# One maximum and one subtraction over all score banks, and ScalarE's exponentials and side work at other steps

### What is the reference?

```python
# x: (4, 128, 128, 32) float32
for _ in range(2):                       # two Haar levels
    w = _dwt2(cur); hps.append(w[..., C:]); cur = w[..., :C]
cur = cur + 0.25 * _axial_mhsa(cur, lp_p)
for l in (1, 0):                         # coarse level (32x32), then fine (64x64)
    mixed = einsum('gd,bhwdc->bhwgc', mix_ws[l], hp_g)     # 3 bands
    cur = _idwt2(concat([cur, hp + gain * _axial_mhsa(mixed, hp_p)]))
# _axial_mhsa, along the columns and then along the rows, 4 heads of 32:
X = _layernorm(x, g, b); Q, K, V = X @ wq + bq, X @ wk + bk, X @ wv + bv
A = softmax(einsum(Q, K) * 32**-0.5); x = (A @ V) @ wp + bp
# then, along the first axis: moving average as trend, and rfft of the rest,
# a (64 x 64) complex matrix per channel over the modes, irfft; trend + filtered
```

### What does the change do?

For fine units VectorE takes one maximum and one subtraction over all four banks, where it took two of each over two banks; the semaphore counts follow. ScalarE takes the exponentials of unit n-1, not n, in step n. TensorE's product of spectral group 0 moves from step 1 to 0, and ScalarE's copies of both spectral groups move from the head of steps 1 and 2 into steps 0 and 1, ahead of the logarithm. In steps where a token copy follows, ScalarE copies the transposed weights with one instruction over both banks, and with two in the others, as before. The tables move side work: first weights from steps 0 and 1 to 1 and 2, band mixing by one step, the coarse bands from steps 6, 7, 8 to 6, 8, 10, their first terms from step 9 to 11, 13, 15, and the mirrored weights of VectorE from steps 17, 19, 21 to 29, 31, 33.

```diff
-BAND_MIX_STEPS = {1: 1, 2: 16}
+BAND_MIX_STEPS = {1: 2, 2: 17}
-QUARTER_STEPS = {16: 0, 17: 1, 18: 2, 19: 3}
+COARSE_WORK_STEPS = {6: 0, 8: 1, 10: 2}
+COARSE_TERM_STEPS = {11: 0, 13: 1, 15: 2}
+QUARTER_STEPS = {18: 0, 19: 1, 20: 2, 21: 3}
-COARSE_MIX_STEPS = {10: (0, 1), 11: (0, 2), 12: (1, 1), 13: (1, 2), 14: (2, 1), 15: (2, 2)}
+COARSE_MIX_STEPS = {12: (0, 1), 13: (0, 2), 14: (1, 1), 15: (1, 2), 16: (2, 1), 17: (2, 2)}
-SPECTRAL_STEPS = {1: 0, 2: 1}
-FIRST_WEIGHT_STEPS = {0: (0, 1), 1: (2, 3)}
+SPECTRAL_STEPS = {0: 0, 2: 1}
+SPECTRAL_COPY_STEPS = {0: 0, 1: 1}
+FIRST_WEIGHT_STEPS = {1: (0, 1), 2: (2, 3)}
-MIRROR_STEPS = {17: 1, 19: 2, 21: 3}
+MIRROR_STEPS = {29: 1, 31: 2, 33: 3}
...
-                if seg.fine:
-
-                    for half in range(2):
-                        slots = slice(2 * half, 2 * half + 2)
-                        nc.vector.tensor_reduce(most[:, slots], src[:, slots], AX.X, ALU.max).then_inc(s_max, 1)
-                        dve.wait_ge(s_max, 2 * u + half + 1)
-                        if u >= 2 and half == 0:
-                            dve.wait_ge(s_pt, u - 1)
-                        nc.vector.tensor_tensor(dst[:, slots], src[:, slots], wide[:, slots], ALU.subtract).then_inc(s_sub, 1)
-                else:
-                    nc.vector.tensor_reduce(most, src, AX.X, ALU.max).then_inc(s_max, 2)
...
+                nc.vector.tensor_reduce(most, src, AX.X, ALU.max).then_inc(s_max, 1)
+                dve.wait_ge(s_max, u + 1)
+                if u >= 2:
+                    dve.wait_ge(s_pt, u - 1)
+                nc.vector.tensor_tensor(dst, src, wide, ALU.subtract).then_inc(s_sub, 1)
...
-                if n == min(FIRST_WEIGHT_STEPS) - 1:
+                if n == 0:
                     center_weights(HIGH)
...
-                coarse_work(n - COARSE_STEP)
+                if n in COARSE_WORK_STEPS:
+                    coarse_work(COARSE_WORK_STEPS[n])
...
-                act.wait_ge(s_sub, 2 * u + 2)
+                act.wait_ge(s_sub, u + 1)
                 nc.scalar.activation(part, part, ACT.Exp).then_inc(s_exp, 1)
...
+                to = prob_t[:, u % 2, 0:size].rearrange("p (k upper q) -> p upper k q", upper=2, q=HALF)
+                src = ps_turned(u)[:, 0:2, 0:size // 2].rearrange("p upper (k q) -> p upper k q", q=HALF)
+                if pair_at(u + 2, TOKENS) is not None:
+                    copy(to, src).then_inc(s_ptc, 2)
+                    return
                 for upper in range(2):
-                    copy(prob_t[:, u % 2, 0:size].rearrange("p (k upper q) -> p upper k q", upper=2, q=HALF)[:, upper],
-                         ps_turned(u)[:, upper, 0:size // 2].rearrange("p (k q) -> p k q", q=HALF)).then_inc(s_ptc, 1)
+                    copy(to[:, upper], src[:, upper]).then_inc(s_ptc, 1)
...
+                if n in SPECTRAL_COPY_STEPS:
+                    copy_spectral(SPECTRAL_COPY_STEPS[n])
                 if pair_at(n, SCALE) is not None:
                     deviations(pair_at(n, SCALE))
-                if segment_of(n):
-                    exponentials(n)
+                if segment_of(n - 1):
+                    exponentials(n - 1)
...
-                if n == COARSE_STEP + 3:
-                    act.wait_ge(s_cbands, 1)
-                    copy(mixed_coarse[:, 0], bands_coarse[:, 0], 0.25).then_inc(s_cmixed, 1)
-                    for g in range(BANDS):
-                        first_terms(bands_coarse[:, 1], mixed_coarse[:, 1 + g], 1, g).then_inc(s_cmix0, 1)
+                if n in COARSE_TERM_STEPS:
+                    g = COARSE_TERM_STEPS[n]
...
+                    first_terms(bands_coarse[:, 1], mixed_coarse[:, 1 + g], 1, g).then_inc(s_cmix0, 1)
...
             for n in range(-4, STEPS):
-                if n in SPECTRAL_STEPS:
-                    copy_spectral(SPECTRAL_STEPS[n])
                 unit_step(n)
...
             copy_attended(STEPS - 3)
+            exponentials(STEPS - 1)
...
-                    pe.wait_ge(s_sub, 2 * u)
+                    pe.wait_ge(s_sub, u)
```

More of the change, by code:

```diff
@@ L1115, in copy_attended, with copy_spectral @@
                          ps_u.rearrange("p (w h q) -> p h w q", h=HEADS, q=seg.queries)).then_inc(s_uc, 1)
+            def copy_spectral(g):
+                act.wait_ge(s_spec, g + 1)
+                copy(spectral[:, 4 * g:4 * g + 4].rearrange("p c t -> p (c t)"), ps_spectral(g)).then_inc(s_firstspec, 1)
             def deviations(p):
@@ L1148, in unit_step @@
                         first_terms(high[:, 0], mixed_fine[:, g], 0, g).then_inc(s_bandmix0, 1)
-                if n == COARSE_STEP + 3:
-                    act.wait_ge(s_cbands, 1)
-                    copy(mixed_coarse[:, 0], bands_coarse[:, 0], 0.25).then_inc(s_cmixed, 1)
-                    for g in range(BANDS):
-                        first_terms(bands_coarse[:, 1], mixed_coarse[:, 1 + g], 1, g).then_inc(s_cmix0, 1)
+                if n in COARSE_TERM_STEPS:
+                    g = COARSE_TERM_STEPS[n]
+                    if g == 0:
+                        act.wait_ge(s_cbands, 1)
+                        copy(mixed_coarse[:, 0], bands_coarse[:, 0], 0.25).then_inc(s_cmixed, 1)
+                    first_terms(bands_coarse[:, 1], mixed_coarse[:, 1 + g], 1, g).then_inc(s_cmix0, 1)
                 if n in LATE_WEIGHT_STEPS:
@@ L1162, in unit_step @@
                     copy(own, own, 0.25).then_inc(s_cscaled, 1)
-            def copy_spectral(g):
-                act.wait_ge(s_spec, g + 1)
-                copy(spectral[:, 4 * g:4 * g + 4].rearrange("p c t -> p (c t)"), ps_spectral(g)).then_inc(s_firstspec, 1)
             for n in range(-4, STEPS):
-                if n in SPECTRAL_STEPS:
-                    copy_spectral(SPECTRAL_STEPS[n])
                 unit_step(n)
@@ L1309, in transposed_weights @@
                 elif u == STEPS - 1:
-                    pe.wait_ge(s_sub, 2 * STEPS)
+                    pe.wait_ge(s_sub, STEPS)
                 elif u >= 2:
```

### What does the profiler show before the change?

How to read it: one execution, slowest core, us unless ns; L and a number is a source line. 1 busy time by engine, 2 the same in 40 slices (tenths; PEclk the granted TensorE clock), 3 DMA queues, 4 the chain that set the end, 5 groups by cost and what they waited for, 6 DMA issues and landing times.

```text
span 295.3 us, 11524 instructions; the slowest of 8 cores (291.4 to 295.3 us)
## 1 busy us (share of the span) xinstructions
PE 258.0 (87%) x4680; PEld 225.7 (76%) x4680; DVE 231.3 (78%) x428; ACT 190.5 (64%) x408; POOL 146.2 (50%) x230
## 2 busy tenths in 40 slices
PE   0777869989769999999999999999999999988883
PEld 0667758877658878898898877889898888777872
DVE  1898736989996998797768879748787899994762
ACT  2943564676765786856766778876678876757221
POOL 4372522557343556565464554646556585523231
PEclk9995966979988999999999999999999999999999
DMA  7970000072110110101111222122212321222203
GB/s 140 212 130 2 2 2 2 0 144 34 16 20 0 22 20 13 19 9 22 20 18 17 48 41 48 42 49 45 45 48 55 70 36 23 36 37 57 43 21 144
DMA packets 36960, 12.96 MB, mean 44 GB/s; under 512 B 32075, under 2 KB 34635, under 8 KB 36908
## 3 DMA queue, kind: packets, MB, share of 16 engines
q1 hardware_dynamic: 36620, 12.19, 20.8%
q10 hardware_dynamic: 288, 0.03, 0.1%
HBM read 6.71 MB, written 4.19 MB: 37 GB/s over the span
## 4 chain that ended last, share of the span: by engine, by line
PE 30%; DVE 15%; issue 3%; ACT 3%; DMA 1%; SPq 1%; POOL 0%; POOLq 0%
PE ps_pair L1273 6%; PE ps_out L1362 6%; PE ps_score L1299 6%; PE ps_pair L1343 6%; DVE row_max L797 5%; DVE prob L801 4%; PE ps_out L1317 2%; DVE by_head L831 2%; ACT prob L1091 2%; PE ps_score L1425 1%; DVE x_var L819 1%; PE ps_pair L1257 1%; ACT u_t L991 1%; DVE att_coarse L876 1%; PE ps_score L1230 1%
## 5 line engine op out<-in xcount | busy, mean ns | idle before, releaser
L1273 PE MATMUL ps_pair<-z_t,w_score 128*128 128x128 f32 x384 | 59.1, 301 | 8.7 <-ACT u_t L991 8.0
L1299 PEld LDWEIGHTS ps_score<-z_t,q_t 32*128 32x128 f32 (+1 forms) x1664 | 48.8, 183 | 19.6 <-issue 19.1
L797 DVE TENSOR_REDUCE row_max<-ps_score 128x8 f32<-128x512 f32 x72 | 49.1, 682 | 15.6 <-PE ps_score L1299 15.6
L991 ACT ACTIVATE prob_t<-ps_out 128x512 f32<-128x512 f32 (+1 forms) x94 | 45.7, 539 | 23.8 <-PE ps_out L1317 23.6
L1273 PEld LDWEIGHTS ps_pair<-z_t,w_score 128*128 128x128 f32 x384 | 50.1, 204 | 13.0 <-issue 10.6
L1299 PE MATMUL ps_score<-z_t,q_t 32*128 32x64 f32 (+2 forms) x1664 | 54.8, 272 | 4.9 <-ACT mode_dft L991 2.8
L1362 PE MATMUL ps_out<-w_out,u_t 128*128 128x132 f32 x384 | 53.3, 284 | 1.6 <-ACT prob_t L991 0.8
L801 DVE TENSOR_TENSOR prob<-ps_score,row_max 128x512 f32<-128x512 f32 x72 | 49.8, 692 | 5.5 <-PE ps_out L1317 3.1
L1362 PEld LDWEIGHTS ps_out<-w_out,u_t 128*128 128x128 f32 x384 | 49.1, 198 | 2.0 <-ACT u_t L991 1.0
L1091 ACT ACTIVATE prob<-prob 128x1024 f32<-128x1024 f32 (+1 forms) x48 | 45.1, 940 | 7.7 <-DVE prob L801 6.4
L676 POOL TENSOR_TENSOR head_pairs<-by_head 128x256 f32<-128x256 f32 x47 | 37.7, 802 | 13.3 <-DVE by_head L831 13.1
(11 more groups left out here) (112 smaller groups left out, 309.2 us busy)
## 6 DMA issues: line engine op xcount, KB each, us to landing
x_rows<-in_x SPq DMA_DIRECT2D x8, 256.0 KB, 6.8
fine<-out_ring SPq DMA_DIRECT2D x48, 32.0 KB, 2.0
x_in<-fine SPq DMA_DIRECT2D x24, 64.0 KB, 2.6
out<-row_diffs SPq DMA_DIRECT2D x4, 256.0 KB, 3.2
x_rows<-fine_out SPq DMA_DIRECT2D x12, 64.0 KB, 2.5
fine_out<-out_ring SPq DMA_DIRECT2D x44, 16.0 KB, 1.5
coarse_rows<-low SPq DMA_DIRECT2D x4, 128.0 KB, 3.5
x_rows<-high SPq DMA_DIRECT2D x2, 256.0 KB, 4.2
```

The lines of the kernel that those rows point to most:

```text
L797: nc.vector.tensor_reduce(most[:, slots], src[:, slots], AX.X, ALU.max).then_inc(s_max, 1)
L991: copy = lambda out, src, scale=1.0: nc.scalar.activation(out, src, ACT.Copy, scale=scale)
L1273: last = mm(out, w_score[:, g.weights, head], tokens, start=True, stop=True)
L1299: last = mm(ps_score[rows, s, to:to + g.length], q_t[chans, u % 2, asking], z_t[chans, p % 2, keys], start=True, stop=True)
```

### What were the times without the change?

| | |
|---|---|
| time, median of 3 runs | 296.99 us (296.12 to 297.73) |
| profiled execution: its own time | 297.12 us |
| its span on the slowest core, from the page | 295.3 us |
| spans of the 8 cores | 291.4 to 295.3 us |
| PE (TensorE) busy | 258.0 us (87%) |
| DVE (VectorE) busy | 231.3 us (78%) |
| ACT (ScalarE) busy | 190.5 us (64%) |
| POOL (GpSimd) busy | 146.2 us (50%) |
| L797 maximum, 128x512, x72 | 49.1 us, 682 ns each |
| L801 subtraction, 128x512, x72 | 49.8 us, 692 ns each |
| L1091 exponentials, x48 | 45.1 us, 940 ns each |

### What did the forecast say?

VectorE was taken to pace part of the span and TensorE the rest. Terms 3 + 1.6 + 1.5 + 2 + 0.5 - 0.6 = 8.0 us took 296.99 to about 289.0, said as 289.8 us for overlap, range 285.5 to 294.5 us.

### What happened to the run time?

The edit saved 2.9% of the run time.

The changed kernel takes 288.1 us (median of 4 runs, 287.56 to 289.44) against 296.81 us for the kernel before on the same chip. The ratio is 0.9711 (95% interval 0.9666 to 0.9756), so 8.6 us less (7.2 to 9.9). The profiled execution took 288.49 us, with a span of 286.6 us on its slowest core against 295.3 us.

What follows compares the result with a forecast made beforehand.

Steps and rivals of the forecast that it cites:

- the two large terms: VectorE's merged maximum and subtraction in fine units, 3 + 1.6 + 1.5 us, and the earlier spectral copies, about 2 us.
- the spectral term: Start-up: copying the second spectral group in step 1, ahead of side work, frees about 2 us of TensorE's 3.0 us wait.
- the early part of the VectorE term: Stretch 60:120: some 11 fine units paced by VectorE pass their saving to the end, 3 us.
- The merged maximum and subtraction: All 36 fine units: two fixed parts fall away, about 0.27 us a unit, near 10 us of VectorE's busy time.
- where TensorE is full: Stretch 150:180: only TensorE's short waits for ScalarE's u_t can shrink, about 1.5 us.
- the late stage: Stretch 240:270: 6 fine units paced by VectorE pass their saving to the end, 1.6 us.
- The later exponential: Stretch 17:120: not waiting for the subtraction just issued relieves part of TensorE's 5.4 us wait for u_t, 0.5 us gained.
- the strongest counter-case: 36 fine units: exponential needed ahead of the transposes, new 0.35 us wait each, 12.6 us, giving 301 us; slower 0.05.
- spread coarse work: Side work of the coarse bands, spread over more steps: counted as nothing.
- The mirrored weights: VectorE's side work moved into a stage with fuller engines: gives back perhaps 0.6 us.

### Why was the prediction right, and which of its steps missed?

The forecast was 289.8 us, 8.0 us less before a small discount for overlap; measured were 288.1 us, 8.6 us less. The direction held, and so did the two large terms as causes; their sizes and one sign did not. That the sum came so near is partly luck: the spectral term was about 2 us too small and the forecast knew nothing of a loss of 2.7 us in the middle of the kernel, while the early part of the VectorE term and the exponential were too large.

**Main cause.** Two parts of the change account for it, each shown alone on the chip. The kernel before with nothing but one maximum and one subtraction for each fine unit took 292.52 us against 297.02 us (ratio 0.9863, 4.1 us by the ratio). The kernel before with nothing but the new start-up order (first spectral product and both copies earlier, weights and band mixing later) took 292.83 us (ratio 0.9878, 3.6 us). Together that is 7.7 of 8.6 us. Each was also put back alone into the changed kernel, which cost 7.0 us for the two halves and 4.3 us for the start-up order. Those add up to more than the whole, so the parts are not independent, and what goes with that on record is the clock: its mean was under 0.98 on 109 of 120 cores in the runs of the kernel before, on 26 of 32 with the merged pair alone, on 17 of 32 with the start-up alone, and on 6 of 32 with the whole change.

**The merged maximum and subtraction, forecast 6.1 us (3 in the early stage that VectorE paces, 1.6 in the late one, 1.5 where TensorE is full).** The mechanism was right: one instruction of 1024 elements takes 1217 or 1224 ns against 682 or 692 ns for 512, so two fixed costs fall away, 0.31 us a unit where 0.27 us was forecast. In the late stage, units 42 to 47, it brought 1.3 us for five units, which is the forecast's 0.27 us each. Where TensorE is full (units 12 to 42) it brought 1.6 to 1.8 us, as forecast. The early stage was oversized: 3 us were forecast for eleven units, which are units 5 to 17, and with the halves put back units 4 to 12 took 1.5 us more and units 12 to 20 0.5 us, which the 1.6 us above already hold. The total came out at 4.1 us alone, 4.9 us by the unit starts of cores at the full clock, and 7.0 us when the halves were put back into the changed kernel. Of the 7.0 us the part over 4.9 goes with cores that ran at a lower mean clock: in one execution four cores at 0.963 to 0.969 had spans of 292.5 to 295.1 us, the other four 285.9 to 288.1 us. Why more cores fall with the halves in place is open.

**The spectral copy, forecast 2 us.** This term was mis-sized most, at half of what it measured or less. It counted TensorE's 3.0 us wait and nothing behind it. The changed kernel with the old start-up put back was 4.3 us slower, and the new start-up alone was 3.6 us faster. On cores that kept the full clock the old order costs 3.5 us in units 0 to 4 (23.23 against 19.77 us). Behind the stall of 2.94 us some cores also fell: on one, the granted clock of the next 10 us was 0.51, which is the 1.2 GHz level almost throughout, and 32 score matmuls took 1.98 us, while another core with the same stall stayed at 1.00 and took 1.12 us for them. In the kernel before all eight cores needed 26.4 us or more for units 0 to 4; after the change the median was 19.8 us. The Trainium skill, "TensorE: Matmul & The Clock Gate", section "Part 1: The HAM clock gate", says that a hardware monitor halves the engine's clock by how busy it was of late, and that the same kernel differs from run to run in it; the traces agree, 0.51 and 1.00 on two cores of one execution. The measured 3.6 to 4.3 us are more than the stall itself: the forecast should have added the chance of a low clock on any of eight cores, of which the slowest counts. The stall is not the only thing ahead of that fall, as one core of the changed kernel, where it is gone, had a clock of 0.59 in the same ten microseconds, and four cores with the merged pair alone, which keeps the stall, had 1.00.

**The later exponential, forecast 0.5 us gained.** The sign was wrong. TensorE's wait for u_t fell as forecast, but the strongest counter-case named in the prediction (the transposes now wait for the exponential, because the variance's logarithm still stands ahead of it) came true at a small size: it was priced at 0.35 us in each of 36 units, 12.6 us (which makes 301.6 us and not 301), and measured 5.2 us of waiting. Without the later exponential the changed kernel waits 6.6 us for u_t and none for the exponential; with it 2.2 us and 5.2 us. By the unit starts at the full clock it costs up to 1.8 us. In time there is no difference that can be measured: 288.45 us without it (ratio 0.9684, against 0.9711 with it, intervals overlapping). In the profiled executions the clock made up for it: without the later exponential five of eight cores were at 0.83 in the stretch 80:90 and took about 1.4 us longer for units 12 to 20, with it none.

**The side work, forecast 0 for the spread coarse work and 0.6 us given back by the mirrored weights.** The mirrored weights do cost 0.4 us where they now stand, and the whole of the moved side work comes to 0.1 us between unit 0 and 47 at the full clock (225.4 against 225.5 us). With the old tables put back the kernel took 290.15 us (ratio 0.9765 against 0.9711), an overlap that leaves open whether the spreading saves a microsecond by keeping clocks up. That it has to do with the clock is seen: in 80:90 seven of eight cores were under the full clock with the old tables and none with the new, and the old tables are also there in the two kernels with one part of the change alone, where seven and eight of eight were under it. In the kernel before, which has them too, only three were, so the tables don't decide it by themselves.

**What the forecast left out.** From unit 12 to 42 the changed kernel is 2.7 us longer than before by the shortest of the eight cores (142.5 against 139.8 us), though VectorE has less to do. With the merged pair alone this stretch takes 138.0 us, so the rest of the change costs 4.5 us in it. With the old side work put back the stretch takes 140.8 us, so the moved side work is 1.7 us of it; with the exponential back in its step it takes 141.9 us, so the later exponential is 0.6 us. About 2.2 us are left. In units 35 to 42, for instance, 33.5 us stand against 32.6 to 33.0 us with the merged pair alone, and neither the exponential, nor the old start-up, nor the old tables brings that back. What is left there is the single copy of the transposed weights over both banks, which in that stage every unit uses. TensorE's outputs of one unit wait in its program for the first copy of the next unit's transposed weights, and with one copy that is the whole of it. A step of the changed kernel on core 7:

```profile
208.66 1.02 ACT L985 ACTIVATE prob_t<-ps_out 128x1024 f32<-128x1024 f32 x1 [0.67 <-PE ps_out L1317]
...
209.80 0.97 PEld L1362 LDWEIGHTS ps_out<-w_out,u_t 128*128 128x128 f32 x8 [0.19 <-issue]
```

and one with the merged pair alone on core 0, where two copies stand in one row:

```profile
214.57 1.08 ACT L981 ACTIVATE prob_t<-ps_out 128x512 f32<-128x512 f32 x2 [0.65 <-PE ps_out L1307]
...
215.50 0.98 PEld L1352 LDWEIGHTS ps_out<-w_out,u_t 128*128 128x128 f32 x8
```

The first load of the outputs' weights (PEld is TensorE's weight load) comes 0.12 us behind the end of the single copy, after an idle time of 0.19 us; with two copies it comes before the second has ended, and with none. Over the whole span such idle times ahead of these loads (named "issue", as the profile shows no releaser for them) are 4.0 to 4.1 us in 17 on every core of the changed kernel, and 0.9 to 1.0 us in one on every core of the three kernels with two copies. They stay at 4.0 to 4.5 us with the halves, the start-up or the side work put back, and are 2.7 us in 10 with the exponential back in its step. So the single copy is the likely cause of the rest; no run changed that copy alone.

### What carries over to other kernels?

Price a stall of TensorE in the start-up twice: once for its length, and once for the low clock that may follow it on any of the cores, since the slowest one is the metric. Count a saving on an engine only in the stages that it paces, and check which instruction the relieved engine's consumer meets next: here the wait for u_t became a wait for the exponential. Where side work is moved, sum the unit starts from end to end, as what one stage gains the next may give back. And look at the clock of all cores beside that sum: the later exponential and the spread side work saved nothing at the full clock, but with one of them taken out five or seven of eight cores lost clock in 80:90, and with both in place none did.

### What did the runs show of the hardware that was not expected?

The clock is not a property of the kernel alone. In one execution of the changed kernel with the old start-up, cores 0 and 1 had the same 2.94 us stall of TensorE at 36 to 39 us, and the granted clock in 40:50 was 0.51 on one and 1.00 on the other; units 0 to 4 took between 23.2 and 26.2 us over the cores. A difference of that size on one core, 3 us, is as large as most of the terms that this change is made of.

A second fall comes later, and no spectral copy is near it. With one maximum and subtraction alone all eight cores had 0.83 in 80:90, with the whole change all eight had 1.00. Ahead of the fall TensorE waits for u_t: on core 0 with one maximum and subtraction alone the longest such wait between 74 and 90 us was 1.9 us, TensorE was busy for 0.58 us of the 2 us in 82:84, and the next 2 us had a clock of 0.57.

```profile
82.00:84.00 2.00, 0.58 (x16) 0.44 (x15) 1.97 (x3) 2.00 (x6) 1.86 (x4) 1.00 0.04 9
84.00:86.00 2.00, 1.52 (x7) 1.55 (x8) 1.61 (x2) 1.30 (x3) 0.14 (x1) 0.57 0.23 33
```

The longest wait for u_t in 74:90 was 0.6 us at most on the cores of the changed kernel, of which none fell in 80:90, 1.1 us with the exponential back in its step, where five fell, and 1.9 us in the kernel before, where three fell. So a longer wait goes with the fall but doesn't decide it.
